# Probabilities times values as three split fp32r passes, in a decoder layer with a new order of its units

## The edit

In units 0 to 6 `values` becomes three fp32r passes, accumulated in the same bank. ScalarE writes the high half of the turned probabilities, VectorE the low half in place of the fp32 copy; V is split in the same way, once a unit. The last unit keeps the single fp32 product. The split output weights are held for two groups instead of four. The order of a unit is new on all four engines.

```diff
-        wo_hi = sb("wo_hi", [P, NH, D], FP32R)
-        wo_lo = sb("wo_lo", [P, NH, D], FP32R)
+        wo_hi = sb("wo_hi", [P, 2, HG, D], FP32R)
+        wo_lo = sb("wo_lo", [P, 2, HG, D], FP32R)
...
-                    pe.wait_ge(ptcopy_done, t + 1)
                     if k:
                         pe.wait_ge(head_lo_done, t)
-                    pe.matmul(headT_bank[:, :], v_tok[:, j, k * P:(k + 1) * P], probT[:, k % 2, :],
-                              start=True, stop=True).then_inc(pv_done, 1)
...
+                    pe.wait_ge(pthi_done, t + 1)
+                    pe.matmul(headT_bank[:, :], v_hi[:, j, own], probT_hi[:, k % 2, :],
+                              start=True, stop=False)
+                    pe.matmul(headT_bank[:, :], v_lo[:, j, own], probT_hi[:, k % 2, :],
+                              start=False, stop=False)
+                    pe.wait_ge(ptcopy_done, t + 1)
+                    pe.matmul(headT_bank[:, :], v_hi[:, j, own], probT_lo[:, k % 2, :],
+                              start=False, stop=True).then_inc(pv_done, 1)
...
# TensorE, a unit
                 item("Q0")
+                scores(u, j, 2)
                 values(0)
                 item("Q1")
-                scores(u, j, 2)
+                item("Q2")
                 output(0)
-                item("Q2")
                 turn(1)
                 item("Q3")
+                scores(u, j, 3)
                 values(1)
                 item("C1")
-                scores(u, j, 3)
-                output(1)
                 item("C2")
                 turn(2)
+                output(1)
+                values(2)
                 item("C3")
-                values(2)
                 scores(u + 1, 1 - j, 0)
-                item("C0")
                 turn(3)
                 output(2)
+                item("C0")
                 values(3)
...
# ScalarE
+                def prob_high(k):
+                    t = 4 * u + k
+                    act.wait_ge(pt_done, t + 1)
+                    two_back(act, pv_done, u, k)
+                    act.copy(probT_hi[:, k % 2, :], probT_bank[:, :]).then_inc(pthi_done, 1)
...
                 item("K")
+                prob_high(0)
                 item("Q0")
                 head_copy(0)
                 item("Q1")
                 exps(u, 2)
                 item("Q2")
+                prob_high(1)
                 item("Q3")
                 head_copy(1)
+                exps(u, 3)
                 item("C1")
-                exps(u, 3)
+                prob_high(2)
                 item("C2")
+                head_copy(2)
+                item("C3")
                 if j == 0 and has_more:
                     split_w(v + 1, 0, proj_count(u, BODY.index("Q1")))
-                item("C3")
-                head_copy(2)
+                prob_high(3)
                 exps(u + 1, 0)
                 item("C0")
+                head_copy(3)
+                item("V")
+                copy_v(u + 1, 1 - j, item_bank(BODY.index("V")))
...
# VectorE
+                def prob_low(k):
+                    t = 4 * u + k
+                    dve.wait_ge(pthi_done, t + 1)
+                    two_back(dve, pv_done, u, k)
+                    dve.tensor_tensor(probT_lo[:, k % 2, :], probT_bank[:, :],
+                                      probT_hi[:, k % 2, :].bitcast(FP32), ALU.subtract
+                                      ).then_inc(ptcopy_done, 1)
...
-                prob_copy(0)
                 cos_item("K")
+                prob_low(0)
+                row_max(u, 2)
+                cos_item("Q0")
+                head_low(0)
                 add_item("K")
-                head_low(0)
-                cos_item("Q0")
                 add_item("Q0")
-                row_max(u, 2)
                 cos_item("Q1")
                 add_item("Q1")
                 invert(u, 2)
-                prob_copy(1)
+                cos_item("Q2")
+                prob_low(1)
+                row_max(u, 3)
+                cos_item("Q3")
+                head_low(1)
+                add_item("Q2")
+                add_item("Q3")
+                invert(u, 3)
+                prob_low(2)
+                accumulate(u, j, 0)
+                head_low(2)
                 add_skip(u + 1, 1 - j)
...
+                row_max(u + 1, 0)
+                prob_low(3)
...
                 invert(u + 1, 0)
                 head_low(3)
+                row_max(u + 1, 1)
+                value_low(u + 1, 1 - j, item_bank(BODY.index("V")))
...
# GpSimd
-                pairs(u + 1, 4 * v + 2 * j + 2, 1 - j)
+                pairs(u + 1, 4 * v + 2 * j + 2, 1 - j, range(0, 3))
                 normalize(u, 3)
+                pairs(u + 1, 4 * v + 2 * j + 2, 1 - j, range(3, HD))
```

More of the change, by code:

```diff
@@ L95, in decoder_kernel @@
         vT = sb("vT", [P, TOK])
-        v_tok = sb("v_tok", [P, 2, TOK])
+        v_hi = sb("v_hi", [P, 2, TOK], FP32R)
+        v_lo = sb("v_lo", [P, 2, TOK], FP32R)
+        v_last = sb("v_last", [P, TOK])
         rot = sb("rot", [P, 2, TOK])
@@ L105, in decoder_kernel @@
         probT = sb("probT", [P, 2, HG * P])
+        probT_hi = sb("probT_hi", [P, 2, HG * P], FP32R)
+        probT_lo = sb("probT_lo", [P, 2, HG * P], FP32R)
         head_hi = sb("head_hi", [P, 2, HG * P], FP32R)
@@ L197, in decoder_kernel @@
         v_turned = sem("v_turned")
+        v_hi_done = sem("v_hi_done")
         v_done = sem("v_done")
@@ L206, in decoder_kernel @@
         pt_done = sem("pt_done")
+        pthi_done = sem("pthi_done")
         ptcopy_done = sem("ptcopy_done")
@@ L480, in values @@
                         pe.wait_ge(v_done, u + 1)
-                    pe.wait_ge(ptcopy_done, t + 1)
                     if k:
                         pe.wait_ge(head_lo_done, t)
-                    pe.matmul(headT_bank[:, :], v_tok[:, j, k * P:(k + 1) * P], probT[:, k % 2, :],
-                              start=True, stop=True).then_inc(pv_done, 1)
+                    own = slice(k * P, (k + 1) * P)
+                    if u == UNITS - 1:
+                        pe.wait_ge(ptcopy_done, t + 1)
+                        pe.matmul(headT_bank[:, :], v_last[:, own], probT[:, k % 2, :],
+                                  start=True, stop=True).then_inc(pv_done, 1)
+                        return
+                    pe.wait_ge(pthi_done, t + 1)
[3 more added lines that the diff above has]
+                              start=False, stop=False)
+                    pe.wait_ge(ptcopy_done, t + 1)
+                    pe.matmul(headT_bank[:, :], v_hi[:, j, own], probT_lo[:, k % 2, :],
+                              start=False, stop=True).then_inc(pv_done, 1)
                 def output(k):
@@ L495, in output @@
                             last = pe.matmul(acc_bank[k // 2][:, (k % 2) * D:(k % 2 + 1) * D],
-                                             hp[:, k % 2, h * P:(h + 1) * P], wp[:, 4 * v + h, :],
+                                             hp[:, k % 2, h * P:(h + 1) * P], wp[:, v % 2, h, :],
                                              start=(h + n == 0), stop=(h == HG - 1 and n == 2))
@@ L796, in split_wo @@
                 act.wait_ge(in_wo, 16 * g + 16)
-                act.copy(wo_hi[:, bass.ds(HG * g, HG), :], wo_raw[:, :, :]).then_inc(wo_hi_done, 1)
+                if g >= 2:
+                    act.wait_ge(wo_done, 4 * NS * (g - 1))
+                act.copy(wo_hi[:, g % 2, :, :], wo_raw[:, :, :]).then_inc(wo_hi_done, 1)
             act.wait_ge(in_xt, 16)
@@ L820, in copy_v @@
                 act.wait_ge(v_turned, u_next + 1)
-                act.copy(v_tok[:, j_next, :], bank_in[:, :]).then_inc(v_done, 1)
+                if u_next == UNITS - 1:
+                    act.copy(v_last[:, :], bank_in[:, :]).then_inc(v_done, 1)
+                else:
+                    act.copy(v_hi[:, j_next, :], bank_in[:, :]).then_inc(v_hi_done, 1)
             def conv_copy(j, i, h, bank_in, count):
@@ L906, in unit @@
                 item("Q2")
+                prob_high(1)
                 item("Q3")
                 head_copy(1)
+                exps(u, 3)
                 item("C1")
-                exps(u, 3)
+                prob_high(2)
                 item("C2")
+                head_copy(2)
+                item("C3")
                 if j == 0 and has_more:
                     split_w(v + 1, 0, proj_count(u, BODY.index("Q1")))
-                item("C3")
-                head_copy(2)
+                prob_high(3)
                 exps(u + 1, 0)
                 item("C0")
+                head_copy(3)
+                item("V")
+                copy_v(u + 1, 1 - j, item_bank(BODY.index("V")))
                 if j == 1:
                     split_wo(v + 1)
-                head_copy(3)
-                item("V")
                 if j == 0 and has_more:
                     split_w(v + 1, 1, proj_count(u, BODY.index("V")))
-                copy_v(u + 1, 1 - j, item_bank(BODY.index("V")))
                 exps(u + 1, 1)
```

(25 more changed lines are left out.)

## What the kernel has to compute

```python
# x: 8 blocks of 128 tokens x 256; each block attends to itself alone
def attention(x, Wq, Wk, Wv, Wo):          # 16 query heads of 128, 4 key/value heads
    q, k, v = rope(x @ Wq.T), rope(x @ Wk.T), x @ Wv.T
    attn = softmax(q @ k.T * 128 ** -0.5)
    return (attn @ v) @ Wo.T               # attn @ v is the product that changes
x = layernorm(x + attention(x, Wq, Wk, Wv, Wo))
x = layernorm(x + long_convolution(ctx, ctx, x, ssm_kernel, D))  # causal, of products of ctx
x = layernorm(x + shared_head_attention(x, W_gate, W_qkv))       # causal, 16 heads of 16
```

## Where the time went without the edit

| What | Value |
|---|---|
| time, median of 3 runs | 355.08 us (354.58 to 357.39) |
| time of the profiled execution | 355.4 us |
| its span, granted clock | 353.5 us, 0.983 |
| TensorE matmul busy | 329.6 us (93%) |
| VectorE busy | 260.6 us (74%) |
| ScalarE busy | 217.5 us (62%) |
| GpSimd busy | 201.2 us (57%) |
| chain that ended last | TensorE 71%, VectorE 15%, GpSimd 5%, ScalarE 3% |

### Its profile

One profiled execution on the slowest core, in us unless ns is written; L12 is line 12 of the kernel. 1 busy time (PEld: TensorE's weight loads), 2 busy tenths in 40 slices (PEclk: granted clock), 3 DMA queues, 4 the chain that ended last, 5 costly groups with the idle time before them and its releaser, 6 DMA issues.

```text
span 353.5 us, 6199 instructions
## 1 busy us (share of the span) xinstructions
PE 329.6 (93%) x2074; PEld 241.9 (68%) x2074; DVE 260.6 (74%) x500; ACT 217.5 (62%) x664; POOL 201.2 (57%) x284
## 2 busy tenths in 40 slices
PE   8978799999999999999999999999979999999982
PEld 3746688788778868868878877865556666566641
DVE  2774975874885884695794695799877889999545
ACT  3648457737756747656756656542336877777871
POOL 0487653765671783682685574299894468832012
PEclk9989999999999999999999999999969999999998
DMA  7911010023000004001004000000000000000000
GB/s 253 354 76 61 1 32 0 1 69 111 3 29 0 2 4 145 32 0 32 0 2 129 1 3 0 0 3 0 2 0 4 0 2 15 18 19 4 13 32 30
DMA packets 5615, 13.08 MB, mean 37 GB/s; under 512 B 848, under 2 KB 3024, under 8 KB 5328
## 3 DMA queue, kind: packets, MB, share of 16 engines
q1 hardware_dynamic: 5040, 11.90, 10.0%
q10 hardware_dynamic: 544, 0.79, 0.7%
HBM read 11.63 MB, written 1.05 MB: 36 GB/s over the span
## 4 chain that ended last, share of the span: by engine, by line
PE 71%; DVE 15%; POOL 5%; issue 4%; ACT 3%; DMA 1%; POOLq 0%; DVEq 0%
PE bank L365 12%; PE bank L495 12%; PE bank L396 8%; PE bank L382 7%; PE bank L484 5%; PE bank L659 4%; PE bank L648 4%; DVE toep L1092 4%; PE bank L614 3%; PE bank L473 3%; PE bank L669 2%; PE bank L643 2%; DVE t_cos L1056 2%; PE bank L623 1%; DMA x_raw<-in_xt 1%
## 5 line engine op out<-in xcount | busy, mean ns | idle before, releaser
L1498 POOL TENSOR_TENSOR prob<-prob,rden 128x512 f32<-128x512 f32 x32 | 33.6, 1051 | 68.7 <-DVE rden L1119 68.7
L1477 POOL TENSOR_TENSOR t_sin<-rot,sin 128x512 f32<-128x512 f32 x40 | 54.3, 1358 | 26.5 <-ACT rot L812 22.3
L842 ACT ACTIVATE prob<-bank,neg_max 128x128 f32<-128x128 f32 x128 | 45.2, 369 | 39.2 <-DVE neg_max L1112 39.2
L495 PE MATMUL bank<-wo_hi,head_hi 128*128 128x256 f32 x128 | 39.1, 305 | 1.8 <-DVE head_lo L1155 1.7
L396 PEld LDWEIGHTS bank<-k_rope,q_rope 128*128 128x128 f32 x256 | 34.2, 196 | 8.5 <-issue 3.3
L968 ACT ACTIVATE prob<-bank,fneg_max 128x128 f32<-128x128 f32 x128 | 36.7, 379 | 2.2 <-DVE fneg_max L1333 2.2
L396 PE MATMUL bank<-k_rope,q_rope 128*128 128x128 f32 x256 | 34.7, 280 | 2.6 <-DVE q_rope L1069 2.6
L365 PE MATMUL bank<-x_hi,w_hi 128*128 128x512 f32 x96 | 36.2, 458 | 0.9 <-ACT y L826 0.5
L495 PE MATMUL bank<-wo_lo,head_hi 128*128 128x256 f32 x128 | 36.0, 282 | 0.0
L495 PE MATMUL bank<-wo_hi,head_lo 128*128 128x256 f32 x128 | 36.0, 281 | 0.0
L1467 POOL TENSOR_TENSOR kv<-ctxT 128x256 f32<-128x256 f32 (+3 forms) x64 | 35.2, 585 | 0.0
(11 more groups left out here) (116 smaller groups left out, 759.9 us busy)
## 6 DMA issues: line engine op xcount, KB each, us to landing
w_raw<-in_wqkv SPq DMA_DIRECT2D x3, 768.0 KB, 5.1
toep<-in_toep SPq DMA_DIRECT2D x8, 256.0 KB, 3.4
wo_raw<-in_wo SPq DMA_DIRECT2D x4, 512.0 KB, 3.6
x_raw<-in_xt SPq DMA_DIRECT2D x2, 512.0 KB, 5.4
ctxT<-in_ctx SPq DMA_DIRECT2D x1, 1024.0 KB, 9.0
x<-in_x SPq DMA_DIRECT2D x1, 1024.0 KB, 9.2
out<-x SPq DMA_DIRECT2D x8, 128.0 KB, 1.7
wf<-in_wf SPq DMA_DIRECT2D x1, 784.0 KB, 4.6
```

What stands on the lines that cost most here:

```text
L495: last = pe.matmul(acc_bank[k // 2][:, (k % 2) * D:(k % 2 + 1) * D], hp[:, k % 2, h * P:(h + 1) * P], wp[:, 4 * v + h, :], start=(h + n == ...
L842: last = act.activation(prob[:, k % 2, h * P:(h + 1) * P], score_bank[k % 2][:, h * P:(h + 1) * P], ACT.Exp, bias=neg_max[:, k % 2, h:h + ...
L1477: pool.tensor_tensor(t_sin[:, par, :].rearrange("p (b t) -> p b t", b=BH), rot[:, par, :].rearrange("p (b t) -> p b t", b=BH), sin[:, :].u ...
L1498: pool.tensor_tensor(own, own, rden[:, k % 2, :].unsqueeze(2).to_broadcast([P, HG, P]), ALU.mult).then_inc(norm_done, 1)
```

## Expected

The prediction took TensorE's own work, and the few waits reaching it, to set the time. From 355.1 us it took 4.8 for the product and 5.4 for waits, added 2 for new waits: 346.9, predicted 347, range 344 to 351 us.

## Timing with the edit

Change in run time: -4.0%.

The changed kernel takes 341.65 us (median of 4 runs, 340.59 to 345.96), the kernel before 355.29 us in the same comparison. The run at 345.96 us is a slow one; the other three have a median of 341.08 us, and the ratio goes by them. It is 0.960, with a 95% interval of 0.955 to 0.965: 14.2 us faster. The profiled execution has a span of 339.2 us at a granted clock of 0.986, against 353.5 us and 0.983.

The account below looks back on a forecast made before the run.

Parts of the forecast that it names:

- The product's own work: Values product on TensorE: fp32 0.87 us against 0.70 us for three split passes, 4.8 us less over 28 block products.
- small new waits: TensorE in the new order, above all at the third block's low half: about 0.3 us a unit, 2 us added.
- The waits that go: C1's listed wait of 0.77 us for Q2's cosine product, in nearly every unit: up to 7 x 0.77 = 5.4 us less.
- The first unit: Not priced separately: counted among the seven units at 0.77 us of waits each and the 28 block products.
- The cause of the old wait: VectorE reaches Q2's cosine product late, adding the skip term (two operations of 0.89 us) just before; C1 waits 0.77 us.
- The way to the other side: Longer turn-to-head chain late at every block: 0.5 us at 28 blocks, 14 us, giving 361 us; slower by over 1%: 0.05.

## Afterwards

### Why the time was below the range

**The main cause.** The change made the kernel faster because TensorE no longer waits in the middle of a unit, and this is the work of the new order together with ScalarE turning out the first thing that the values product needs. The new order, the fp32 product and a copy by ScalarE give 343.6 us, 0.964 of the kernel before and a span 12.3 us shorter (341.2 against 353.5 us); their steady unit of 26.13 us shows no wait. The same order with that copy on VectorE gives 354.3 us, 0.999 of the kernel before. The split product adds the last 2 us or so. More than half of the gain needs only one line: the kernel before with VectorE's skip term moved takes 347.6 us, 7.5 us less. Which of the other moves give the rest is not shown, and no run has the fp32 product with ScalarE's copy in the old order.

**The product's own work: right, with its price beside it.** The prediction had 0.87 us for the fp32 product and 0.70 us for three passes, 4.8 us over 28 products. The timeline after has 0.70 us where nothing waits, against 0.86: 4.5 us. Of this the low halves take back 0.25 us a unit, since 26.13 - 4 x 0.16 = 25.49 us would be the unit without them and it takes 25.74. The prediction's 2 us for small new waits, above all for the third block's low half, was right too: 7 x 0.25 = 1.8 us, and the third block's third pass, which starts 0.27 us late, is all of it within the rounding. So the split is worth 2 to 3 us net, and not the 4.8 us that it looks like.

**The waits that go: the step that failed.** The prediction valued them at 7 x 0.77 = 5.4 us, from the list of waits. A steady unit of before takes 27.59 us and its work 26.13 us, so TensorE lost 1.46 us a unit: 1.03 us at C1, the convolution product behind the second block's values, 0.26 us ahead of the second output product, and 0.17 us in two other places. The list of waits shows only 0.77 us of it. At C1, 0.16 us of the loss lies under the record of the product before, which lasts 1.02 us though the next work can start after 0.86, and 0.10 us in C1 itself, which takes 1.07 instead of 0.97 us after the wait. At the second output product there is no bracket at all: the scores' record, 1.05 us long, fills the time. So a wait shorter than the overrun is not seen, and a longer one is seen short. The prediction took TensorE as busy in about 171 of the 175 us from 55 to 230 us; the view has 170.3, and with 1.46 us lost in every 27.59 us it was at work in about 166. For the six steady units the forecast of the waits was 6 x (1.46 - 0.77) = 4.1 us too little. The Trainium skill, "Perfetto Trace Analysis", on the tensor engine instruction, says that the profiler estimates a matmul's end rather than observing it. The trace agrees: TensorE is shown busy for all of 150.00 us between 55 and 205 us, both with the changed kernel and with the one without waits, though the first loses 0.25 us a unit.

**The first unit: left out of the sum.** From its first projection to its mark, the transposes of V, it took 27.7 us before and 24.3 us after, 3.4 us less, where the prediction counted it as one more steady unit (0.17 x 4 + 0.77 = 1.45 us, less 0.3 us of small waits). That is 2.2 us too little, and with the 4.1 us above it makes up the 6 us or so by which the time lies under the forecast. Before, the starts of TensorE show two long losses there: 1.56 us ahead of the first output product (2.37 us behind the scores instead of 0.81) and 1.28 us at C1. Neither stands in the trace of the changed kernel. With the skip term moved and the first head's low half set ahead of the addition for K, the first output product no longer waits, but the second one then waits for its head (1.2 us), and the kernel takes 347.7 us, as with the skip term moved alone (347.6 us). That last trace can't be compared at this place, since TensorE reached it 1.3 us later at a lower granted clock (0.53 from 28 to 30 us and 0.62 from 30 to 32 us, against 1.00 in both stretches in the kernel before). What the first head's place is worth by itself stays open.

The sum in spans: six units of 1.46 - 0.25 + 0.64 = 1.85 us, 11.1 us, and 3.3 us from the first one give 14.4 us; the spans differ by 14.3 us.

**The cause of the old wait: right, but not the whole of it.** The prediction named VectorE's skip term ahead of the cosine product of Q2. Moving that one line in the kernel before gave 347.6 us, more than half of the whole gain. In the changed kernel the same line put back costs only 3.4 us (spans of 342.6 against 339.2 us, 0.47 us a steady unit). C1 stands later there, and the loss appears at the low halves of the second and third blocks instead. The two prices are not parts of one sum.

**The way to the other side: real, and avoided by the order.** The prediction feared that the longer chain comes late at every block, and priced it at 361 us, with 0.5 us for each block. With the split product in the old order the kernel took 389.0 us, and a unit waited 7 us, 1.7 us a block: by the list of waits TensorE waited for the high half at 24 of 28 products, and VectorE, which takes its work in order, stood 53.9 us in front of low halves. The new order puts more of TensorE's work between a turn and its values: a projection and scores for the first two blocks (2.3 us), where the old one has the projection alone (1.4 us), an output product for the third and an output and a convolution product for the fourth. On VectorE the cosine products of K and Q2 now go ahead of the first two low halves and no longer queue behind them.

### What to carry to other kernels

Measure waits on TensorE by the distance between starts against the same piece of work elsewhere in the trace where nothing waits: a list that goes by modelled ends showed half of the loss here. When an order is rearranged, ask which engine makes the first thing the next matmul needs and what stands in its queue ahead of it; the same copy on another engine was worth 10.3 us. Parts of such a change can't be priced one by one and added: the order alone gave 0.8 us, the split alone cost 33.9 us, and both together gained 14.2 us.

### What was not expected of the hardware

Three fp32r passes of 128x512 are only 0.16 us shorter than one fp32 matmul (0.70 against 0.86 us at a granted clock of 1.00). The Trainium skill, "TensorE: Matmul & The Clock Gate", under the back-to-back gap, gives a width of 512 about 216 ns between isolated matmuls at full clock, and about 131 ns in a sustained stream of weight loads and matmuls. The timelines here have 232 ns between fp32r matmuls that each load weights of their own (0.93 us for four), and the measurement decides. Moving between fp32 and fp32r matmuls costs nothing that the starts show: scores followed by split values take 1.59 us, which is 0.89 + 0.70.
